# 22 entries of the first quad's score maxima taken in the projection's last four steps, and one-pass sums of the following values

**Profile.** How to read it: one execution, slowest core, us unless ns; L and a number is a source line. 1 busy time by engine, 2 the same in 40 slices (tenths; PEclk the granted TensorE clock), 3 DMA queues, 4 the chain that set the end, 5 groups by cost and what they waited for, 6 DMA issues and landing times. The chain is left out here.

```text
span 2824.6 us, 42256 instructions
## 1 busy us (share of the span) xinstructions
PE 2547.2 (90%) x15264; PEld 1478.9 (52%) x15264; DVE 1457.0 (52%) x1770; ACT 1091.5 (39%) x2555; POOL 690.6 (24%) x548
## 2 busy tenths in 40 slices
PE   6999998699799999178899999999999999796999
PEld 5777776477577776022233333333333333374777
DVE  4555555567343322256666565666566651144764
ACT  3454544111022121024465555555565556311111
POOL 1334332223034231111131313131312222101321
PEclk9999998799899999568899999999999999898999
DMA  4111200332344444722242424242324220263332
GB/s 118 45 45 45 89 30 30 108 132 91 134 155 170 167 173 155 159 47 55 51 100 61 105 57 103 54 100 66 81 75 87 57 57 16 98 234 130 97 132 74
DMA packets 180901, 267.02 MB, mean 95 GB/s; under 512 B 11408, under 2 KB 67472, under 8 KB 180752
## 3 DMA queue, kind: packets, MB, share of 16 engines
q1 hardware_dynamic: 178576, 256.62, 30.7%
q0 software_dynamic: 2176, 8.39, 0.9%
HBM read 172.43 MB, written 92.27 MB: 94 GB/s over the span
## 5 line engine op out<-in xcount | busy, mean ns | idle before, releaser
L2040 ACT ACTIVATE exps_b<-banks_b 128x512 f32<-128x512 f32 (+3 forms) x1280 | 616.4, 532 | 557.0 <-PE banks_b L1913 553.9
L2079 DVE TENSOR_REDUCE piece_peaks_b<-banks_b 128x4 f32<-128x2048 f32 x192 | 440.3, 2293 | 365.7 <-PE banks_b L1878 365.7
L1913 PE MATMUL banks_b<-queries_b,keys_b 97*128 97x512 f32 (+3 forms) x1280 | 464.9, 437 | 58.9 <-DMA queries_b<-minus_peaks_T_b 32.7
L1913 PEld LDWEIGHTS banks_b<-queries_b,keys_b 97*128 97x128 f32 x1280 | 206.0, 195 | 510.4 <-ACT exps_b L2040 384.6
L1796 POOL TENSOR_TENSOR exps_b<-exps_b,since_b 128x512 f32<-128x512 f32 x128 | 163.7, 1279 | 700.7 <-ACT exps_b L2040 700.7
L1932 PE MATMUL banks_b<-exps_b,values_b 128*32 128x512 f32 (+3 forms) x2560 | 315.7, 567 | 0.4 <-POOL exps_b L1796 0.2
L1943 PE MATMUL banks_b<-exps_b,ones_b 128*32 128x512 f32 (+3 forms) x2560 | 312.0, 561 | 0.0
L1878 PE MATMUL banks_b<-keys_high_b,queries_high_b 32*128 32x512 f32 (+3 forms) x1664 | 158.6, 423 | 57.4 <-DVE piece_peaks_b L2079 20.6
L1878 PEld LDWEIGHTS banks_b<-keys_high_b,queries_high_b 32*128 32x128 f32 x1664 | 73.5, 193 | 156.9 <-issue 77.1
L1008 ACT ACTIVATE xT_high_e<-banks_e 128x512 fp32r<-128x512 f32 x64 | 34.3, 601 | 282.0 <-PE banks_e L202 282.0
L401 POOL TENSOR_TENSOR probs_a<-probs_a,over_sums_a 128x512 f32<-128x512 f32 x64 | 66.0, 1042 | 283.9 <-DVE over_sums_a L729 283.9
(11 more groups left out here) (259 smaller groups left out, 4492.1 us busy)
## 6 DMA issues: line engine op xcount, KB each, us to landing
queries_b<-qT SPq DMA_DIRECT2D x96, 256.0 KB, 5.2
keys_b<-kT SPq DMA_DIRECT2D x96, 256.0 KB, 5.4
x_e<-x SPq DMA_DIRECT2D x16, 1024.0 KB, 6.0
result_e<-x SPq DMA_DIRECT2D x16, 1024.0 KB, 5.5
x_a<-x SPq DMA_DIRECT2D x8, 1024.0 KB, 7.8
result_a<-x SPq DMA_DIRECT2D x8, 1024.0 KB, 5.4
x<-result_a SPq DMA_DIRECT2D x8, 1024.0 KB, 4.3
x<-result_e SPq DMA_DIRECT2D x8, 1024.0 KB, 7.5
```

Of the source, the lines that this page charges most:

```text
L1913: pe.matmul(out[:, 0 : CHUNK - q0], keys[0 : ROWS + 1, j // TT, h, tile(j % TT)], queries[0 : ROWS + 1, c, h, q0:], start=True, stop=True, ...
L2040: act.activation(exps[u % KEPT][:, h, 0:width], bank[:, 0:width], ACT.Exp, scale=B_SCALE).then_inc(bank_drained, 1)
L2079: dve.tensor_reduce(piece_peaks[:, :, a, 3 + k], four, AX.X, ALU.max).then_inc(entry_taken, 1)
```

**Starting point.**

| what | before |
|---|---|
| time, median of 3 | 2821.03 us |
| profiled execution: its own time / span | 2826.23 / 2824.6 us |
| projection, 785 to 1125 us of the span: TensorE busy, granted clock | 338.11 of 340 us, 0.99 |
| the same: VectorE, ScalarE, GpSimd busy | 106.48, 72.17, 113.15 us |
| 1125 to 1182.5 us: TensorE busy, granted clock | 3.25 of 57.5 us, 0.52 |
| DMA from 1130 to 1183 us | 11.23 MB, mean 212 GB/s |
| 1182.5 to 1355 us (first quad): TensorE busy, granted clock | 138.35 of 172.5 us, 0.72 |
| 1355 to 1509 us: TensorE busy, granted clock | 143.50 of 154 us, 0.97 |
| one reduce of a whole entry on VectorE (128x2048) | 2.29 us |
| write of keys' row of ones by GpSimd, in the start of the attention | 6.92 us, from 1131.27 |

**Computes.**

```python
# x: 2 sequences of 2048 tokens of 512, after a layer norm; 16 heads of 32
q = (x @ Wq).reshape(B, T, H, Dh)
k = (x @ Wk).reshape(B, T, H, Dh)
v = (x @ Wv).reshape(B, T, H, Dh)
scores = jnp.einsum('bthd,bshd->bhts', q, k)
mask = jnp.tril(jnp.ones((T, T), dtype=scores.dtype))
scores = scores * mask
attn = jax.nn.softmax(scores / T ** 0.5, axis=-1)
out = jnp.einsum('bhts,bshd->bthd', attn, v).reshape(B, T, H * Dh)
return out @ Wo
```

**Change tried.**

`Maxima` holds the tiles and semaphores of the maxima across both stages. In the last four steps of the projection, which make the first sequence's tokens, 22 entries of the second sequence's first four heads are filled and reduced, at six places in each step, in banks that are free there; their queries and keys are loaded back when the second sequence's are all stored. The attention takes the second sequence first. Nothing is left of the three entries ahead of the first quad, and the first quad has the plan of a middle one, one entry in each of 36 units. The attention's first loads are the first chunk's queries and keys; the others are issued after the write of the first peak row. The sums of following values are now made from high and low parts with matrices of the one-pass type: four matmuls each in place of two float32 ones. The parts cost further instructions of ScalarE (values twice, highs of the running sums), VectorE (lows in place of copies) and GpSimd (lows of the running sums).

```diff
+QC = T // CHUNK
+AHEAD = 22
+class Maxima:
...
+        diagonals = [n for n in range(AHEAD) if self.entries[n][0] == "diagonal"]
+        others = iter([n for n in range(AHEAD) if self.entries[n][0] != "diagonal"])
+        places = [(i, place) for i in range(CHUNKS - QC, CHUNKS) for place in range(6)][2:]
+        self.early = {
+            (i, place): diagonals.pop(0) if place == 2 and diagonals else next(others) for i, place in places[:AHEAD]
+        }
...
 project_qkv, block.sync
-            with sp.Fori(0, BATCH) as b:
+            for b in range(BATCH):
+                if b == BATCH - 1:
+                    sp.wait_ge(queries_stored, 16 * STORES * CHUNKS_PER_SEQUENCE * b)
+                    sp.wait_ge(keys_stored, 16 * STORES * CHUNKS_PER_SEQUENCE * b)
+                    for each in range(QC):
+                        maxima.load_queries_high(sp, qT, D * (BATCH - 1), each)
+                        maxima.load_keys_high(sp, kT, D * (BATCH - 1), each, maxima.keys_high)
 project_qkv, block.gpsimd
+                for n in range(TT):
+                    pool.wait_ge(rest_high, TT * i + n + 1)
+                    pool.tensor_tensor(
+                        rest_parts.low[:, n, :], rest[:, n, :], rest_parts.high[:, n, :].bitcast(fp32), ALU.subtract
+                    ).then_inc(rest_low, 1)
 project_qkv, block.tensor
+                        if m in (0, 2):
+                            entry(place + m // 2, spare)
...
-                    pe.wait_ge(rest_ready, RESTS * i + n + 1)
+                    pe.wait_ge(rest_low, TT * i + n + 1)
                     out = banks[:, SUM_BANK + n, :]
-                    pe.matmul(out, after[:], values[:, t, :], start=True, stop=False)
-                    pe.matmul(out, ones[:], rest[:, n, :], start=False, stop=True).then_inc(sums_filled, 1)
+                    pe.matmul(out, after_mask[:], value_parts.high[:, t, :], start=True, stop=False)
+                    pe.matmul(out, after_mask[:], value_parts.low[:, t, :], start=False, stop=False)
+                    pe.matmul(out, all_ones[:], rest_parts.high[:, n, :], start=False, stop=False)
+                    pe.matmul(out, all_ones[:], rest_parts.low[:, n, :], start=False, stop=True).then_inc(sums_filled, 1)
 project_qkv, block.scalar
+                for n, t in enumerate(from_last):
+                    act.wait_ge(bank_filled, start + V0 + n + 1)
+                    act.activation(values[:, t, :], banks[:, V_BANK + n, :], ACT.Copy)
+                    act.activation(value_parts.high[:, t, :], banks[:, V_BANK + n, :], ACT.Copy).then_inc(value_high, 1)
+                for n in range(TT):
+                    act.wait_ge(rest_ready, RESTS * i + n + 1)
+                    act.activation(rest_parts.high[:, n, :], rest[:, n, :], ACT.Copy).then_inc(rest_high, 1)
 causal_product_attention
+        EARLY_TURNS = {BEFORE: {0: 0}, FIRST: {1: 1, 4: 2}}
-            if phase == MIDDLE:
+            if phase in (FIRST, MIDDLE):
                 return {u: [divmod(slots.index(u) + AHEAD, ENTRIES)] for u in slots}
...
-            load_queries_high(0, 0)
-            load_keys_high(0, 0)
-            for dst, name in ((upto, "upto"), (identity, "identity"), (since, "since"), (counts, "later_counts")):
-                sp.dma_start(dst[:], w[name]).then_inc(constants_loaded, 16)
-            for c in range(1, QC):
-                load_queries_high(0, c)
-                load_keys_high(0, c)
+            sp.dma_start(identity[:], w["identity"]).then_inc(constants_loaded, 16)
             load_queries(0, 0)
             load_keys(0, 0)
-            load_values(0)
-            load_later(0, 0)
-            for c in range(1, QC):
-                load_queries(0, c)
-                load_keys(0, c)
-            for c in range(QC):
-                sp.wait_ge(keys_high_loaded[c], 16)
-                load_keys_high(1, c)
+            def load_others():
+                load_values(0)
+                load_later(0, 0)
+                for c in range(1, QC):
+                    load_queries(0, c)
+                    load_keys(0, c)
+                for c in range(QC):
+                    load_keys_high(1, c)
+                    if c < QC - 1:
+                        load_queries_high(1, c)
...
             for u in range(UNITS):
                 at(-1, u)
+            load_others()
             for g in range(QUADS):
```

More of the change, by code:

```diff
@@ L1132, with __init__, sbuf, sem @@
 QUADS = BATCH * B_HEADS // QUAD
-def project_qkv(nc, x_in, qT, kT, v, later, w):
+QC = T // CHUNK
+AHEAD = 22
+class Maxima:
+    def __init__(self, nc, ctx):
+        def sbuf(name, shape, dt=fp32):
+            return ctx.enter_context(nc.sbuf_tensor(f"{name}_m", shape, dt))
+        def sem(name):
+            return ctx.enter_context(nc.semaphore(f"{name}_m"))
+        self.entries = []
+        for c in range(QC):
+            self.entries += [("whole", TT * c + t, k) for t in range(TT) for k in range(c)]
+            self.entries += [("diagonal", c, c), ("third", c, c), ("second_and_fourth", c, c)]
+        self.last_entry = [self.entries.index(("second_and_fourth", c, c)) for c in range(QC)]
+        diagonals = [n for n in range(AHEAD) if self.entries[n][0] == "diagonal"]
[4 more added lines that the diff above has]
+        }
+        self.order = list(self.early)
+        self.queries_high = sbuf("queries_high", [P, T], f32r)
+        self.keys_high = sbuf("keys_high", [P, T], f32r)
+        self.upto = sbuf("upto", [P, P])
+        self.piece_peaks = sbuf("piece_peaks", [P, QUAD, TQ, 3 + QC - 1])
+        self.queries_high_loaded = [sem(f"queries_high_loaded{c}") for c in range(QC)]
+        self.keys_high_loaded = [sem(f"keys_high_loaded{c}") for c in range(QC)]
+        self.entry_filled, self.entry_taken = sem("entry_filled"), sem("entry_taken")
+        self.upto_loaded, self.peaks_set = sem("upto_loaded"), sem("peaks_set")
+    def diagonals_by(self, i):
+        return sum(step <= i and self.entries[n][0] == "diagonal" for (step, _), n in self.early.items())
+    def set_peaks(self, pool):
+        pool.memset(self.piece_peaks[:], 0.0).then_inc(self.peaks_set, 1)
+        pool.wait_ge(self.peaks_set, 1)
+        pool.memset(self.piece_peaks[:, :, TQ - 1, 0:1], -BIG).then_inc(self.peaks_set, 1)
+    def load_queries_high(self, sp, qT, row, c):
+        sp.dma_start(
+            self.queries_high[:, CHUNK * c : CHUNK * (c + 1)].bitcast(fp32),
+            qT[0, row : row + QUAD_DIM, CHUNK * c : CHUNK * (c + 1)],
+        ).then_inc(self.queries_high_loaded[c], 16)
+    def load_keys_high(self, sp, kT, row, c, keys_high):
+        sp.dma_start(
+            keys_high[:, CHUNK * c : CHUNK * (c + 1)].bitcast(fp32),
+            kT[0, row : row + QUAD_DIM, CHUNK * c : CHUNK * (c + 1)],
+        ).then_inc(self.keys_high_loaded[c], 16)
+    def fill(self, pe, n, four, keys_high):
+        kind, a, k = self.entries[n]
+        c = a // TT if kind == "whole" else a
+        if kind == "whole":
+            blocks = [(0, a, TT * k, TT)]
+        elif kind == "diagonal":
+            blocks = [(t, TT * c + t, TT * c + t, 1) for t in range(TT)]
+        elif kind == "third":
+            blocks = [(0, TT * c + 2, TT * c, 2)]
+        else:
+            blocks = [(0, TT * c + 1, TT * c, 1), (1, TT * c + 3, TT * c, 3)]
+        for at, i, j, tiles in blocks:
+            for h in range(QUAD):
+                rows = slice(B_DIM * h, B_DIM * (h + 1))
+                last = pe.matmul(
+                    four[:, h, P * at : P * (at + tiles)], self.queries_high[rows, tile(i)],
+                    keys_high[rows, P * j : P * (j + tiles)], start=True, stop=True,
+                )
+        last.then_inc(self.entry_filled, 1)
+    def take(self, dve, n, four, scratch, count):
+        kind, a, k = self.entries[n]
+        peaks = self.piece_peaks
+        dve.wait_ge(self.entry_filled, count)
+        if kind == "whole":
+            dve.tensor_reduce(peaks[:, :, a, 3 + k], four, AX.X, ALU.max).then_inc(self.entry_taken, 1)
+        elif kind == "diagonal":
+            by_block = scratch[:].rearrange("p h (t s) -> p h t s", s=P)
+            dve.tensor_tensor(
+                by_block, four.rearrange("p h (t s) -> p h t s", s=P),
+                self.upto[:].rearrange("p (a b s) -> p a b s", a=1, b=1).broadcast_to([P, QUAD, TT, P]), ALU.mult,
+            ).then_inc(self.entry_taken, 1)
+            dve.wait_ge(self.entry_taken, count)
+            return dve.tensor_reduce(peaks[:, :, TT * a : TT * a + TT, 1], by_block, AX.X, ALU.max)
+        elif kind == "third":
+            dve.tensor_reduce(peaks[:, :, TT * a + 2, 2], four[:, :, 0 : 2 * P], AX.X, ALU.max).then_inc(self.entry_taken, 1)
+        else:
+            dve.tensor_reduce(peaks[:, :, TT * a + 1, 2], four[:, :, 0:P], AX.X, ALU.max)
+            dve.tensor_reduce(peaks[:, :, TT * a + 3, 2], four[:, :, P:], AX.X, ALU.max).then_inc(self.entry_taken, 1)
@@ L1143, in project_qkv @@
```

(100 more changed lines are left out.)

123 lines of the change are left out of this document (46 added, 77 removed).

**Predicted.** The prediction took TensorE to bound the projection (busy 338 of 340 us). The projection gains 2 us and the first quad ends 89 us earlier: 2821 - 2 - 89 = 2730 us, range 2702 to 2756.

**Effect.** The kernel now needs 3.1% less time.

The changed kernel takes 2731.76 us (median of 4 runs, 2730.13 to 2737.83) against 2820.2 us before (4 runs); the ratio is 0.9686, with a 95% interval from 0.9667 to 0.9704. It is 88.4 us faster. The profiled execution spans 2736.2 us, before it was 2824.6. Each of the two took some 6 us longer than the median of its kernel (2737.83 against 2731.76, 2826.23 against 2820.2), so a difference between two traces can lie some us away from the difference of the medians.

A forecast was written before the change was run, and what follows sets the result against it.

The forecast's parts named there:

- The sums give 25 us: Projection: one-pass matmuls cut a step's four sums from 6.9 to 3.7 us, some 25 us in eight steps.
- The entries cost 20 us in the projection: Projection: the 22 entries add 88 one-pass matmuls on TensorE, an estimated 20 us.
- 3 us of stalls: Projection: allowance of 3 us, though VectorE's reduces of 2.3 us should fit between the places.
- The first scores start near 1144 us: Attention start: only 1.5 MB and GpSimd's write of ones until 1138 stand ahead; before, scores waited until 1182.5 us.
- The fifth unit can't start before 1178 us: Attention start: second chunk's peak row queued behind 7.5 MB, 35 us; the early start is worth only the first four units.
- The first quad then runs like a middle one: First quad, 36 entries instead of 56: from 1178 to about 1322 us, 89 us earlier; the largest term.
- The 10 us for a slow clock: First quad: 10 us added to 134 us for its other units, for a clock that starts low.
- The later quads keep their pace: Attention behind the first quad: no change in time.
- The way to a slower kernel: Projection: each entry holds TensorE 3.2 us, +45 us, first quad's end unmoved: 2866 us; chance of slower 0.02.

**Why the prediction was right.**

The forecast was 2730 us with a range from 2702 to 2756; 2731.8 us were measured. The main cause of the outcome is that the first quad of the attention no longer holds the 22 maximum entries that nobody had taken ahead of it: with the entries put back into the attention, and the one-pass sums and the order of the first loads kept, the kernel took 2776.5 us, 44.7 more. The one-pass sums are worth 22.0 us: with the float32 sums put back the kernel took 2753.8 us. Some 22 us are left over from 88.4, and no run isolates them. They fit the shorter queue of loads ahead of the first peak row, which holds the row maxima that the first scores need: with the entries back the first scores started 31.4 us after the projection's last store was issued, and before the change 56.6 us after it. That the total came out within 2 us of the forecast is in part luck, as errors of several us, told below, cancelled each other.

- **The sums give 25 us, since TensorE bounds the projection.** Right. A step of the projection without entries went from 42.2 to 39.1 us, and the added work of ScalarE and GpSimd stayed hidden: with the float32 sums back and that work kept, a step with six entries took 46.1 us in place of 43.0.
- **The entries cost 20 us in the projection, and 3 us of stalls.** The sum was near, 14.5 + 7.1 = 21.6 us, but by luck, as both sizes were off. An entry cost 0.66 us and not 4 x 0.23 = 0.92: in a whole entry, four matmuls over 32 rows each, at four different row groups, took 0.51 us together and did not follow each other at 0.23 us, by which they would have taken 0.40 + 3 x 0.23 = 1.09. The count was off too: the 22 entries are 136 matmuls and not 88, as some are filled in smaller pieces. The page "TensorEngine Tiling (Array Packing)" of the Trainium skill, section "Key Properties", says that tiles of the array operate independently and that different ones can run matmuls in parallel; the trace agrees with its 0.51 us for four. The stalls weren't between the places. They were one wait of 4.63 us for keys loaded back from memory, which the forecast did not name, and a clock of 0.50 for 4.6 us behind it.
- **The first scores start near 1144 us, after 1.5 MB of loads and GpSimd's write of ones.** The time was right (1144.5 us), but by luck, as the last link was another. GpSimd was done at 1135.4 and not at 1138; the first reduction of peaks on VectorE began only at 1141.1, released by the load of a constant that stood behind the queries and keys.
- **The fifth unit can't start before 1178 us, as its peak row is queued behind 7.5 MB.** Right, at 1178.8 us: the row was finished at 1152.3 us and issued at 1169.9, when the queue had issued those loads. With the row moved ahead of 4.75 MB of them, the unit started at 1159.7 us and the kernel took 2714.1 us. With the first row behind all loads the kernel lost only 9.2 us, although the first scores came 29 us later.
- **The first quad then runs like a middle one, and ends 89 us earlier.** Right in kind: its end moved by 93.8 us in the traces, of which 3.2 are the projection's, so 90.6 are to be held against the 89. Where two entries stood in a unit, TensorE waited for VectorE's reduce of one before it could fill the next: with a shorter reduce of the whole entries, and the entries back, 25.4 of the 44.7 us were gone (in the traces 17.4 of the 37.0 us by which the quad ended later), while the same short reduce in the changed kernel moved 0.5 us. The 10 us for a slow clock was too much. In the two runs in which TensorE didn't stop ahead of the fifth unit, with the first peak row behind all loads and with the second one ahead of most, the clock was 1.00 from there on and not 0.95, and the rest of the quad 4.9 us shorter.
- **The later quads keep their pace.** Little clear of the scatter speaks against it. The later quads took 1012.8 us in the trace of the changed kernel and 1008.5 before, but between 1008.4 and 1011.2 in four variants of the changed kernel with the same work there.
- **The way to a slower kernel, 3.2 us of TensorE for each entry in the projection,** didn't occur. The places are far enough apart for a reduce of 2.29 us to end in between, and an entry cost 0.66 us.

It stays open how the part of the 44.7 us that a short reduce doesn't give back divides between TensorE's work on more entries, the waits at the entries that weren't cut, and the clock, which stayed at 0.85. From the profiles an estimate can be made. From the fifth unit to the end of the first quad TensorE was busy for 173.35 us with the short reduce and for 151.14 in the changed kernel. The difference is 22 us. It did 68 matmuls more, 17 entries of four; at the 0.66 us that an entry cost in the projection these are 11 us, and the clock would be the other 11.

**What to carry to other kernels.**

In a pipelined loop in which each turn prepares the next one's inputs, time the first turn against a middle one. Here it was some 227 us from the first score matmul to the last, against an estimated 144 (scaled from 140 us for 156 of 160 score matmuls). After the change it was 171 us: most of the difference went away when its preparation was moved into a stage in which VectorE was idle two thirds of the time. A tiny transfer that gates a unit should be issued ahead of bulk loads that are needed later; here an 8 KB row that was finished at 1152.3 us was issued only at 1169.9, behind 7.5 MB. TensorE stood still for 17.9 us, and the profile named no releaser for it. And an earlier start of the first piece is worth only what the next gate leaves of it: 29 us at the first unit were worth 9.2 us of the kernel's time.

**What the runs showed of the hardware.**

- A stop of TensorE of 4.63 us cost 7.1 us: behind it the granted clock was 0.50 for 4.6 us, and matmuls followed each other after 0.43 us in place of 0.23, though TensorE had been busy without a gap before.
- Where TensorE was held back by many short waits, the granted clock fell and rose again and again. With the entries back in the attention it was 0.50 from 1197 to 1207 us, 1.00 from 1257 to 1267 and 0.66 in the 10 us after that, and 0.83 on average over 203 us. With one entry in a unit, in the changed kernel, it was 0.50 and 0.77 in the first two stretches of 10 us behind the fifth unit and 1.00 over the other 134 us of the quad.
- Behind a single long stop (29.7 us, with the first peak row behind all loads) the clock was 0.57 for the first four units and 1.00 from the fifth on. Behind two shorter stops (19.8 and 17.9 us, in the changed kernel) it was 0.58 for the first four units and 0.95 from the fifth on.
- Issuing a transfer took longer behind many others: in the changed kernel three issues of 256 KB took 1.4 us together at 1128.7 us, as nearly the first of the stage, and 4.35 us at 1149.9, behind 2.75 MB. A small transfer that the queue issues later is late by the sum of such times, here from 1152.3 to 1169.9 us.
